# A two-slot plain scatter for expert outputs, with the routing weights applied at the reload

## The chip, the core and the metric

The kernel runs on one core of a Trainium2 chip. The core has five engines that run their own instruction streams and meet at semaphores: TensorE (PE, matrix multiplication; PEld is its loading of weights), VectorE (DVE), ScalarE (ACT), GpSimd (POOL) and SyncE (SP, which here only issues transfers). Sixteen DMA engines move the data between the chip's main memory (DRAM) and the on-chip memory; POOL issues the indirect transfers (those whose rows are picked by an index), SP nearly all others. The metric is the device time of the whole program in microseconds (us).

## What is computed

A graph layer with attention over 50,000 edges updates 3,125 node rows of 256 float32 values. A feed-forward layer with six experts follows, in which each node uses its two best experts. The change touches the second layer alone:

```
h1 = relu(features @ expert_w1[e] + expert_b1[e])      # 256 -> 256, for each of 6 experts
h2 = relu(h1 @ expert_w2[e] + expert_b2[e])
expert_out = h2 @ expert_w3[e] + expert_b3[e]
sel = take_along_axis(expert_out, top_i)               # the two experts of each node
combined = sum(sel * routing_weights)                  # a softmax over the two best scores
x = x + combined
```

## The kernel before

The nodes lie in `NW` = 25 windows of 128 (the last has `TAIL` = 53). The first 1,040 us or so are the graph layer. From there `finish` and `choose` (DVE) normalize the nodes, score them and pick two experts for each node. POOL's `scatter` then writes each node's normalized row, with its six expert weights and its number beside it, into the two experts' lists in DRAM (`expert_rows`). Each list is cut into tiles of `TW` = 256 rows; there are `NT` = 30 tiles at most, and the loop always runs 30.

The tile loop is a pipeline over the engines, each in its own fixed order:

- SP, `load_expert(t)` and `load_rows_of(t)`: waits until tile t-4 is finished on DVE (semaphore `s_y`), then issues three weight matrices of 256 KB, two bias transfers and the tile's 264 KB of rows into one of `UT` = 4 buffers.
- PE, in the order `layer2(t)`, `turn(t+2)`, `layer1(t+1)`, `layer3(t)`. `turn` transposes a tile's rows (L1068) and needs all the tile's transfers; `layer1` and `layer2` are L1075, `layer3` is L1097; each layer is 8 matmul records in the trace.
- ACT copies the transposed rows out (L832) and applies bias and relu after layers 1 and 2 (L839, L847).
- DVE, `weigh_tile(t)`: adds the third bias (L1550), copies the node numbers into an index (L1553), and multiplies each row by its weight for this expert (L1556). It waits for layer 3 and for `s_added`.
- POOL, `add_tile(t)`: two indirect transfers (L609) that add the tile's rows onto `result` in DRAM. `result` starts as a copy of the node rows (SP, L472 to L474). As adds onto one row must not overlap, POOL waits for each tile's two adds to land before it goes on.

```
with pool.Fori(0, NT // 2) as i:
    for v in range(2):
        add_tile(2 * i + v, v)
        pool.wait_ge(s_add[v], 16 * TB * i + 16 * TB)
        pool.sem_inc(s_added, 1)
```

`s_added` starts at 2, so DVE may work on tile t when the adds of tile t-2 have landed. At the end SP copies `result` to the output, DRAM to DRAM (L505). At the start ACT's queue loads small constants, among them the biases; SP's loads the edges and the nodes.

Of the kernel before, what the change touches and what calls it, by code (L numbers as in the profile page):

```python
# [16 lines left out]
P = 128  # L17
# [46 lines left out]
TILE_DMAS = 6  # L64
UT = 4
NTP = -(-(NT + 2) // UT) * UT
# [4 lines left out]
def bass_gnn_moe(nc, x, src, dst, edge_attr, gnn_W, a_src, a_dst, edge_W, edge_b, gnn_bias,  # L71
# [3 lines left out]
    with ctx:  # L75
# [14 lines left out]
        result = nc.dram_tensor("result", (NODES + TW, C), F32).ap()  # L90
# [112 lines left out]
        b3_tile, at = carve(at, [P, UT, C])  # L203
# [4 lines left out]
        y_out, at = carve(at, [P, 2 * TB, C])  # L208
        assert at <= ring_end
        pad_rows, at = carve(ring_end, [P, TB, ROW])  # L210
# [32 lines left out]
        b12_tile = sb("b12_tile", [P, UT, 4])  # L243
# [8 lines left out]
        node_idx = sb("node_idx", [P, 2, TB], I32)  # L252
# [105 lines left out]
        s_add = sems("s_add", 2)  # L358
        s_added = sem("s_added")
        s_out = sem("s_out")  # L360
# [34 lines left out]
        def _(sp):  # L395
# [76 lines left out]
            sp.dma_start(result[0:(NW - 1) * P, :].rearrange("(w p) c -> p w c", p=P), xs[:, 0:NW - 1, :]).then_inc(s_pads, 16)  # L472
            sp.dma_start(result[(NW - 1) * P:NODES, :], xs[0:TAIL, NW - 1, :]).then_inc(s_pads, 16)
            sp.dma_start(result[NODES:NODES + TW, :].rearrange("(j p) c -> p j c", p=P), pad_rows[:, :, H:ROW]).then_inc(s_pads, 16)  # L474
# [19 lines left out]
            sp.wait_ge(s_pads, 16 * (4 + NE))  # L494
# [15 lines left out]
        def _(pool):  # L510
# [47 lines left out]
            pool.wait_ge(s_wt2, 16 * (1 + 2 * NE + 4))  # L558
# [54 lines left out]
            with pool.Fori(0, NT // 2) as i:  # L613
                for v in range(2):
                    add_tile(2 * i + v, v)
                    pool.wait_ge(s_add[v], 16 * TB * i + 16 * TB)
# [4 lines left out]
        def _(act):  # L621
# [3 lines left out]
            with nc.allow_non_contiguous_dma("small weight columns"):  # L625
# [134 lines left out]
            act.wait_ge(s_wt2, 16 * (1 + 2 * NE + 4))  # L760
# [73 lines left out]
            def layer1(t, u, v):  # L834
                act.wait_ge(s_l1, t + 3)
                act.wait_ge(s_l2, t + 1)
                act.sem_inc(s_gate_act, 1)
                for m in range(2):
                    a = act.activation(hT1[:, v, m * TW:(m + 1) * TW], bank[v][:, m * TW:(m + 1) * TW], ACT.Relu, bias=b12_tile[:, u, m:m + 1])  # L839
                a.then_inc(s_h1, 1)  # L840

            def layer2(t, u, v):
                act.wait_ge(s_l2, t + 3)
# [746 lines left out]
```

## Time and profile before

| | before |
|---|---|
| median of 3 runs | 1470.63 us (1470.38 to 1473.19) |
| span of the profiled execution | 1475.2 us |
| PE busy | 1005.0 us, 68% |
| DVE busy | 902.6 us, 61% |
| POOL busy | 675.2 us, 46% |
| ACT busy | 525.1 us, 36% |
| mean granted PE clock | 0.709 of full speed |

The profile is of one execution, and its span is the only time that is given for that execution; it lies 4.6 us above the median of the timed runs. Busy shares are means over stages with different limits: the graph layer fills most of the span, and the tile loop with its end is about the last 270 us. Trace times below are microseconds from the start of the span.

### The profile page before, as it was taken

To read this page: it belongs to the slowest core of one execution; us is meant where nothing else is said; L and a number is where in the kernel's file an instruction comes from. 1 tells how busy PE (TensorE), PEld (TensorE's weight loads), DVE (VectorE), ACT (ScalarE), POOL (GpSimd) and SP (SyncE) were. 2 spreads that over 40 slices of the span, in tenths; PEclk is the share of its full clock that TensorE was granted. 3 is DMA by queue.
4 is the path that set the end of the run, shared out by engine and by line. 5 is a ranking of instruction groups with operands and counts; after the bars stand their busy time and mean duration, and the time that the engine had idled before them with its cause. 6 is when DMAs were issued, how large, how long until landed. Compare 5 with 4: busy or idle time off the path is not lost. (4 is left out here: it accounts for less than half of the span.)

```text
span 1475.2 us, 27829 instructions
## 1 busy us (share of the span) xinstructions
PE 1005.0 (68%) x3954; PEld 588.6 (40%) x3955; DVE 902.6 (61%) x2131; ACT 525.1 (36%) x1427; POOL 675.2 (46%) x822
## 2 busy tenths in 40 slices
PE   0865777777778787777307999999553038877771
PEld 0443333333333333333205555555332027666661
DVE  1667666676676766667798999999855301111110
ACT  0232233333333333333207777777322112322220
POOL 1001777777777777777502122222005634343342
PEclk9888555555555555555558999999655569999996
DMA  4211788888888888888207888888003647867665
GB/s 124 63 51 55 229 248 247 247 244 246 249 248 246 243 249 250 249 244 243 86 0 219 237 240 240 237 238 239 14 0 119 194 146 182 206 162 177 172 177 128
DMA packets 181662, 272.53 MB, mean 185 GB/s; under 512 B 31702, under 2 KB 109383, under 8 KB 181578
## 3 DMA queue, kind: packets, MB, share of 16 engines
q1 hardware_dynamic: 144010, 195.84, 42.2%
q0 software_dynamic: 32160, 75.93, 21.8%
q10 hardware_dynamic: 5472, 0.55, 0.3%
q14 instruction: 16, 0.13, 0.0%
q8 instruction: 4, 0.07, 0.0%
HBM read 185.26 MB, written 90.11 MB: 187 GB/s over the span
## 5 line engine op out<-in xcount | busy, mean ns | idle before, releaser
L547 POOL DMA_INDIRECT arena<-node_tab,idx x440 | 423.6, 963 | 119.2 <-issue 113.0
L973 PE MATMUL banks<-big,hotT 128*128 x1320 | 324.2, 416 | 17.0 <-DVE hotT L1271 10.0
L1019 PE MATMUL banks<-msg,prod 128*128 128x264 f32 x880 | 235.4, 407 | 27.9 <-DVE msg L1366 27.9
L1283 DVE TENSOR_REDUCE sums<-prod 128x16 f32<-128x544 f32 x220 | 158.4, 720 | 125.8 <-ACT prod L699 124.3
L973 PEld LDWEIGHTS banks<-big,hotT 128*128 128x128 bf16 x1320 | 162.8, 130 | 166.3 <-issue 110.7
L963 PE MATMUL banks<-we_T,ea_T 24*128 24x256 bf16 x442 | 126.3, 385 | 116.1 <-DMA ea_T<-ea_log 94.2
L1019 PEld LDWEIGHTS banks<-msg,prod 128*128 128x128 f32 x880 | 150.8, 191 | 112.4 <-issue 97.1
L573 POOL COPY big<-run 128x264 f32 x110 | 59.0, 536 | 261.6 <-DVE run L1381 154.4
L699 ACT ACTIVATE prod<-arena 128x16 f32<-128x16 f32 x220 | 50.9, 232 | 338.5 <-DMA arena<-node_tab,idx 326.8
L609 POOL DMA_INDIRECT result<-arena,node_idx x60 | 93.8, 1563 | 168.4 <-issue 83.5
L1550 DVE TENSOR_TENSOR arena<-banks,arena 128x512 f32<-128x512 f32 x30 | 20.8, 692 | 242.3 <-POOLq L617 143.7
L1276 DVE TENSOR_TENSOR prod<-renc,banks 128x528 f32<-128x528 f32 x220 | 154.9, 704 | 17.7 <-issue 15.2
L693 ACT ACTIVATE renc<-banks 128x512 f32<-128x512 f32 x221 | 132.0, 597 | 72.5 <-DVE prod L1276 55.3
L1366 DVE TENSOR_TENSOR msg<-arena,alpha 128x512 f32<-128x512 f32 x220 | 152.5, 694 | 0.0
L1075 PE MATMUL banks<-arena 128*128 128x256 f32 x488 | 128.9, 412 | 1.2 <-ACT arena L839 1.2
L963 PEld LDWEIGHTS banks<-we_T,ea_T 24*128 24x128 bf16 x442 | 28.6, 99 | 214.8 <-issue 214.8
L1381 DVE SCALAR_TENSOR_TENSOR run<-run,keep,banks 128x264 f32<-128x264 f32 x220 | 108.2, 492 | 2.0 <-PE banks L1019 1.9
L1075 PEld LDWEIGHTS banks<-arena 128*128 128x128 f32 x488 | 100.5, 212 | 16.3 <-issue 1.8
L1068 PE MATMUL banks<-ident,arena 128*128 128x128 f32 x128 | 24.5, 325 | 95.0 <-DMA arena<-expert_rows 94.9
L534 POOL COPY idx<-src_col 128x4 int32 (+1 forms) x111 | 25.1, 227 | 134.5 <-DMA node_tab<-hf 133.9
L737 ACT ACTIVATE key<-iota_free,drel_col 128x128 f32<-128x128 f32 x220 | 74.6, 386 | 0.0
L1287 DVE SCALAR_TENSOR_TENSOR alpha<-sums 128x16 f32 x220 | 55.4, 252 | 31.4
(263 smaller groups left out, 1057.3 us busy)
## 6 DMA issues: line engine op xcount, KB each, us to landing
row_log<-arena SPq DMA_DIRECT2D x220, 272.0 KB, 4.1
arena<-row_log SPq DMA_DIRECT2D x220, 272.0 KB, 3.1
arena<-in_L_ffn_expert_w_dram SPq DMA_DIRECT2D x96, 256.0 KB, 3.8
drel_b<-drel_log SPq DMA_DIRECT2D x112, 128.0 KB
arena<-expert_rows SPq DMA_DIRECT2D x32, 264.0 KB, 3.8
arena<-node_tab,idx POOLq DMA_INDIRECT x440
arena<-in_L_ffn_expert_b_dram SPq DMA_DIRECT2D x32, 128.0 KB, 4.2
node_tab<-hf SPq DMA_DIRECT2D x25, 136.0 KB, 1.7
```

Of the source, the lines that this page charges most:

```text
L547: pool.indirect_dma_start(out=gath[:, u, j, :], out_offset=None, in_=node_tab[:, :], in_offset=bass.IndirectOffsetOnAxis(ap=idx[:, p, c:c ...
L609: pool.indirect_dma_start(out=result[:, :], out_offset=bass.IndirectOffsetOnAxis(ap=node_idx[:, v, j:j + 1], axis=0), in_=y_out[:, v * TB ...
L693: act.activation(renc[:, v, :, :, 0:D], bank[4 + v].rearrange("p (j h d) -> p j h d", j=2, h=H), ACT.Relu).then_inc(s_relu, 1)
L737: a = act.activation(distance[:, j, :], iota_free[:, 0:P], ACT.Abs, bias=flat(drel_col[:, ds(k, 1), j:j + 1]), scale=-1.0)
L963: t = mm(bank[4 + v][:, j * C:(j + 1) * C], ea_T[:, u // 2, v, j * P:(j + 1) * P], we_T[:, :], start=True, stop=True)
L973: t = mm(bank[2 * v + j][:, 0:CA], hotT[:, u, j * P:(j + 1) * P], flat(h_parts[:, ds(w, 1), s, :]), start=s == 0, stop=s == 2)
L1019: t = mm(bank[v][:, 0:ROW], hot[:, v, j, 0:P], msg[:, v, j, :], start=j == 0, stop=j == 1)
L1075: o = mm(out[:, m * TW:(m + 1) * TW], w_tile[:, u * 3 + n, kb, m * P:(m + 1) * P], rhs[:, kb * TW:(kb + 1) * TW], start=kb == 0, stop=kb == 1)
L1276: dve.tensor_tensor(prod[:, v, :, :, 0:D1], renc[:, v, :, :, :], banks[:, 2 * v:2 * v + 2, 0:CA].rearrange("p j (h d) -> p j h d", h=H), A ...
L1283: dve.tensor_reduce(sums[:, v, :, :], prod[:, v, :, :, :], AX.X, ALU.add).then_inc(s_sum, 1)
L1366: dve.tensor_tensor(msg[:, u % RU, :, H:ROW].rearrange("p j (h d) -> p j h d", h=H), gath[:, u, :, H:HALL].rearrange("p j (h d) -> p j h d ...
L1381: dve.scalar_tensor_tensor(run[:, v, :], run[:, (v - 1) % RU, :], keep[:, ds(k, 1)], bank[v][:, 0:ROW], ALU.mult, ALU.add).then_inc(s_acc, 1)
```

## The change

The tile's rows no longer go out weighted and added. DVE adds only the bias and writes the tile to one of four buffers. It also works out an index: a node's own number for its first choice, plus `YR` = 4,224 for its second (the second weight is stored with a minus sign, which marks it), and a spare row for padding. POOL writes the tile to `y_rows`, plainly, two slots of `YR` rows. No two writes meet, so POOL, once it has sent tile t, waits only for tile t-2. When all tiles are out, SP reloads both slots in ten transfers, DVE multiplies each by its weight (`mix`) and adds it onto the node rows in the on-chip memory, and SP stores these to the output in five.

With that, the copy that prepares `result` is gone; the third biases of all experts are loaded once, at the start on ACT's queue (`b3_all`), and the first two are read in place by ACT (a register load in each `layer1` and `layer2`), so that a tile has four transfers in place of six. POOL's loop is written out. `choose` gains two small operations.

```diff
-TILE_DMAS = 6
+TILE_DMAS = 4
...
             sp.wait_ge(s_xn2, NG + 1)
-            sp.dma_start(result[0:(NW - 1) * P, :].rearrange("(w p) c -> p w c", p=P), xs[:, 0:NW - 1, :]).then_inc(s_pads, 16)
-            sp.dma_start(result[(NW - 1) * P:NODES, :], xs[0:TAIL, NW - 1, :]).then_inc(s_pads, 16)
...
-                sp.dma_start(b12_tile[:, u, :], flat(eb12[:, ds(e, 1), :])).then_inc(s_tile[u], 16)
-                sp.dma_start(b3_tile[:, u, :], flat(expert_b3[ds(e, 1), :].partition_broadcast(P))).then_inc(s_tile[u], 16)
...
-            sp.wait_ge(s_added, 2 + NT)
-            sp.dma_start(out, result[0:NODES, :]).then_inc(s_out, 16)
-            sp.wait_ge(s_out, 16)
+            for v in range(UT):
+                sp.wait_ge(s_add[v], 16 * TB * (NT // UT + (v < NT % UT)))
+            for c in range(NW // YC):
+                for k, y in ((0, first_y), (1, second_y)):
+                    at_row = k * YR + c * YC * P
+                    sp.dma_start(y[:, c * YC:(c + 1) * YC, :],
+                                 y_rows[at_row:at_row + YC * P, :].rearrange("(w p) c -> p w c", p=P)).then_inc(s_yload[c], 16)
...
+            for c in range(NW // YC):
+                sp.wait_ge(s_total, c + 1)
+                sp.dma_start(out[c * YC * P:(c + 1) * YC * P, :].rearrange("(w p) c -> p w c", p=P),
+                             xs[:, c * YC:(c + 1) * YC, :]).then_inc(s_out, 16)
...
-            pool.sem_inc(s_added, 2)
-
-            def add_tile(t, v):
+            pool.sem_inc(s_added, UT)
+            for t in range(NT):
+                v = t % UT
+                pool.wait_ge(s_yidx, t + 1)
                 pool.wait_ge(s_y, t + UT + 1)
-                pool.sem_inc(s_gate_pool, 1)
                 for j in range(TB):
                     pool.indirect_dma_start(
-                        out=result[:, :], out_offset=bass.IndirectOffsetOnAxis(ap=node_idx[:, v, j:j + 1], axis=0),
-                        in_=y_out[:, v * TB + j, :], in_offset=None, compute_op=ALU.add).then_inc(s_add[v], 16)
...
+                        out=y_rows[:, :], out_offset=bass.IndirectOffsetOnAxis(ap=node_idx[:, v, j:j + 1], axis=0),
+                        in_=y_out[:, v * TB + j, :], in_offset=None).then_inc(s_add[v], 16)
+                if t >= 2:
+                    pool.wait_ge(s_add[(t - 2) % UT], 16 * TB * ((t - 2) // UT + 1))
                     pool.sem_inc(s_added, 1)
...
+            act.dma_start(flat(b3_all[:, :, :]), expert_b3.rearrange("e c -> (e c)").partition_broadcast(P)).then_inc(s_wt2, 16)
             act.dma_start(bias_b[:, :], gnn_bias.partition_broadcast(P)).then_inc(s_wt2, 16)
...
             def layer1(t, u, v):
+                e = act.value_load(tile_expert[0:1, ds(t, 1)], min_val=0, max_val=NE - 1)
                 act.wait_ge(s_l1, t + 3)
...
-                link(dve.tensor_tensor(r_g[4], r_g[2], r_g[3], ALU.mult))
+                link(dve.scalar_tensor_tensor(r_g[4], r_g[2], -1.0, r_g[3], ALU.mult, ALU.mult))
+                link(dve.tensor_tensor(mix[:, 1, ws], r_g[2], r_g[3], ALU.mult))
+                link(dve.tensor_copy(mix[:, 0, ws], r_g[3]))
...
+                dve.tensor_tensor(node_idx[:, u, :].unsqueeze(2), second_of[:, u, 0, :].unsqueeze(2), node, ALU.add).then_inc(s_yidx, 1)
                 dve.wait_ge(s_l3, t + 3)
-                dve.wait_ge(s_added, t + 1)
-                y = y_out[:, v * TB:(v + 1) * TB, :]
-                rows = rows_in[:, u * TB:(u + 1) * TB, :]
                 dve.tensor_tensor(y, bank[4 + v].rearrange("p (j c) -> p j c", j=TB),
-                                  b3_tile[:, u, :].unsqueeze(1).broadcast_to([P, TB, C]), ALU.add).then_inc(s_yb, 1)
...
-                for j in range(TB):
-                    o = dve.tensor_scalar(y[:, j, :], y[:, j, :], rows[:, j, ds(e, 1)], None, ALU.mult)
-                o.then_inc(s_y, 1)
+                                  b3_all[:, ds(e, 1), :].broadcast_to([P, TB, C]), ALU.add).then_inc(s_y, 1)
...
+            def total(c, ws, rows):
+                dve.wait_ge(s_yload[c], 32)
+                for k, y in ((0, first_y), (1, second_y)):
+                    for w in range(ws.start, ws.stop):
+                        m = dve.scalar_tensor_tensor(xs[rows, w, :], y[rows, w, :], mix[rows, k, w:w + 1], xs[rows, w, :], ALU.mult, ALU.add)
+                    link(m)
+                dve.sem_inc(s_total, 1)
```

POOL's stream, where the tiles' outputs leave. Before, this is its loop of two tiles; an index buffer and a pair of `y_out` rows belong to each of two slots, and each pair of transfers is followed by a wait for its own landing (`s_add0`, `s_add1`):

```order
L613 ISA
L609 DMA result<-arena,node_idx 3381x256 [waits s_y]
L609 DMA result<-arena,node_idx 3381x256
L616 ISA
L606 REGISTER_ALU [waits s_add0]
L609 DMA result<-arena,node_idx 3381x256 [waits s_y]
L609 DMA result<-arena,node_idx 3381x256
L613 REGISTER_ALU [waits s_add1]
```

Now the stream has no loop; these are tiles 0, 1, 3 and the start of 4, of 30 (`alpha` is the memory in which `y_out` now lies):

```order
L627 DMA y_rows<-alpha,node_idx 8448x256 [waits s_scat3,s_scat2,s_scat0,s_scat1,s_y,s_yidx]
L627 DMA y_rows<-alpha,node_idx 8448x256
L627 DMA y_rows<-alpha,node_idx 8448x256 [waits s_y,s_yidx]
...
L627 DMA y_rows<-alpha,node_idx 8448x256 [waits s_add0,s_y,s_yidx]
L627 DMA y_rows<-alpha,node_idx 8448x256
L627 DMA y_rows<-alpha,node_idx 8448x256 [waits s_add1,s_y,s_yidx]
```

The wait behind each tile for its own landing has become a wait, ahead of tile t, for that of tile t-3.

SP's stream, one tile of the loads in the loop, from its wait for DVE on. Before (`b_tile` is `b12_tile`; the third bias went to `b3_tile` in `arena`):

```order
L485 ISA [waits s_y]
L485 DMA arena<-in_L_ffn_expert_w_dram 128x2x256 x3
L486 ISA
L486 DMA b_tile<-eb 128x4
L487 ISA
L487 DMA arena<-in_L_ffn_expert_b_dram 128x256
L490 REGISTER_ALU
L490 TENSOR_LOAD tile_row
L490 ISA x2
L491 ISA
L491 DMA arena<-expert_rows 128x2x264
```

And now:

```order
L491 ISA [waits s_y]
L491 DMA arena<-in_L_ffn_expert_w_dram 128x2x256 x3
L494 REGISTER_ALU
L494 TENSOR_LOAD tile_row
L494 ISA x2
L495 ISA
L495 DMA arena<-expert_rows 128x2x264
```

The two bias transfers that stood between the weights and the rows are gone.

SP's stream at its end. Before, one transfer follows the loop:

```order
L490 ISA x2
L491 ISA
L491 DMA arena<-expert_rows 128x2x264
L498 REGISTER_ALU
L498 COMPARE_AND_BRANCH
L505 DMA out_dram<-result 64x12500 [waits s_tile3,s_tile2,s_added,s_tile1,s_tile0]
L75 UNCONDITIONAL_BRANCH [waits s_out]
```

Now the reload stands there (`big` and `arena` are the memory of the two slots), and the stores wait for DVE's sums (`s_total`):

```order
L502 COMPARE_AND_BRANCH
L513 DMA big<-y_rows 128x6x256 [waits s_add0,s_add1,s_tile3,s_add2,s_tile2,s_add3,s_tile1,s_tile0]
L513 DMA arena<-y_rows 128x6x256
...
L517 DMA big<-y_rows 53x256
L517 DMA arena<-y_rows 53x256
L520 DMA out_dram<-xs 128x6x256 [waits s_total] x4
L523 DMA out_dram<-xs 53x256 [waits s_total]
L77 UNCONDITIONAL_BRANCH [waits s_out]
```

Fifteen transfers stand in the place of one, and ten of them are issued with no wait between them.

## Rows read from the trace of the kernel before

**Rows 1.** The chain that ended last, in its last stretch: start, us, what.

```profile
1237.63 5.31 DMA result<-arena,node_idx
1243.86 1.55 POOL result L609
...
1458.12 1.55 POOL result L609
```

**Rows 2.** Waits from 1237 to 1452, who waited for whom: us, times, longest.

```profile
DVE arena L1550 <- POOLq L617: 143.7, 21, 7.7
...
PE banks L1068 <- DMA arena<-expert_rows: 43.7, 23, 3.4
```

**Rows 3.** Timeline of all engines, one tile's output to a later tile's rows.

```profile
1332.34 0.69 DVE L1550 TENSOR_TENSOR arena<-banks,arena 128x512 f32<-128x512 f32 x1 [6.88 <-POOLq L617]
...
1333.17 0.62 DVE L1556 TENSOR_SCALAR arena<-arena 128x256 f32<-128x256 f32 x2
...
1333.97 1.40 SPq L485 DMA_DIRECT2D arena<-in_L_ffn_expert_w_dram  x3
...
1335.52 0.50 SPq L486 DMA_DIRECT2D b_tile<-eb  x1
...
1337.48 0.38 SPq L491 DMA_DIRECT2D arena<-expert_rows  x1
...
1341.61 1.09 PE L1068 MATMUL banks<-ident,arena 128*128 128x128 f32 x4 [2.81 <-DMA arena<-expert_rows]
```

**Rows 4.** Timeline of PE in the loop's first tiles: start, us, what.

```profile
1209.90 1.97 PE L1075 MATMUL banks<-arena 128*128 128x256 f32 x8 [1.23 <-ACT arena L839]
...
1213.87 1.89 PE L1097 MATMUL banks<-arena 128*128 128x256 f32 x8
1215.59 1.89 PE L1075 MATMUL banks<-arena 128*128 128x256 f32 x8
...
1221.21 1.89 PE L1075 MATMUL banks<-arena 128*128 128x256 f32 x8
```

**Rows 5.** Timeline of SP at the end.

```profile
1462.07 0.61 SPq L505 DMA_DIRECT2D out_dram<-result  x1
```

**Rows 6.** DMA issues: out<-in, queue, count, KB, us to landing.

```profile
out_dram<-result SPq DMA_DIRECT2D x1, 3125.0 KB, 12.7
```

**Rows 7.** Waits in the first 90 us, DVE for the edges.

```profile
DVE arena L1156 <- DMA arena<-in_edge_attr_dram: 23.2, 1, 23.2
```

**Rows 8.** DMA throughput from 8 to 14, in 40 slices.

```profile
GB/s 22 24 30 22 28 22 29 23 29 29 22 21 21 21 21 21 22 22 29 17 21 21 22 23 22 22 22 22 23 29 22 22 22 22 21 21 21 21 29 22
```

**Rows 9.** Stretches: us, busy PE PEld DVE ACT POOL, PEclk, DMA share, GB/s.

```profile
1237.00:1300.00 63.00, 49.97 (x242) 42.19 (x240) 11.69 (x33) 19.56 (x44) 23.61 (x16) 1.00 0.83 201
...
1135.00:1145.00 10.00, 4.17 (x18) 2.11 (x16) 0.64 (x3) 2.83 (x7) 6.59 (x10) 0.67 1.03 341
```

**Rows 10.** Timeline of DVE in `choose`.

```profile
1105.79 0.17 DVE L1504 TENSOR_TENSOR big<-big,is_node 128x16 f32<-128x16 f32 x1
```

**Rows 11.** Timeline of POOL in `scatter`, while `result` is being filled.

```profile
1138.60 0.19 POOL L585 COPY place_idx<-place 128x2 int32 x1
...
1141.87 0.19 POOL L585 COPY place_idx<-place 128x2 int32 x1
```

**Rows 12.** POOL's scatter L589: ns min/median/max, first and last start; landing.

```profile
L589 POOL DMA_INDIRECT expert_rows<-run,place_idx x50: 966/970/1495, 1115.7 to 1196.5; - x50
...
DMA to landing us min/median/max: 2.4/3.0/6.7
```

**Rows 13.** Timeline of ACT beside PE, while PE had its data.

```profile
1214.22 0.84 ACT L839 ACTIVATE arena<-banks,b_tile 128x256 f32<-128x256 f32 x2 [0.84 <-PE banks L1075]
```

**Rows 14.** DMA throughput from 26 to 32, in 40 slices, as nodes load.

```profile
GB/s 355 307 348 314 300 321 355 321 307 335 335 335 321 314 321 328 341 294 287 369 348 328 287 321 341 321 328 307 348 294 253 164 62 21 20 20 20 41 20 20
```

**Rows 15.** Groups of DVE by line: busy us, mean ns, idle before.

```profile
L1381 DVE SCALAR_TENSOR_TENSOR run<-run,keep,banks 128x264 f32<-128x264 f32 x220 | 108.2, 492 | 2.0 <-PE banks L1019 1.9
```

**Rows 16.** Timeline of PE just after a wait of 3.47 us.

```profile
1227.45 3.62 PE L1075 MATMUL banks<-arena 128*128 128x256 f32 x8
```

More of the change, by code:

```diff
@@ L63 @@
 DUMP = SPARE + TW
-TILE_DMAS = 6
+TILE_DMAS = 4
 UT = 4
+YR = -(-(NODES + UT * TW) // P) * P
+YC = 6
 NTP = -(-(NT + 2) // UT) * UT
@@ L89, in bass_gnn_moe @@
         expert_rows = nc.dram_tensor("expert_rows", (DUMP + TOPK * P, ROW), F32).ap()
-        result = nc.dram_tensor("result", (NODES + TW, C), F32).ap()
+        y_rows = nc.dram_tensor("y_rows", (TOPK * YR, C), F32).ap()
         drel_log = nc.dram_tensor("drel_log", (NKP, EB), BF16).ap()
@@ L242, in bass_gnn_moe @@
         rden = sb("rden", [P, GW, H])
-        b12_tile = sb("b12_tile", [P, UT, 4])
+        b3_all = sb("b3_all", [P, NE, C])
         before = sb("before", [P, P])
@@ L251, in bass_gnn_moe @@
         place_idx = sb("place_idx", [P, RU, TOPK], I32)
-        node_idx = sb("node_idx", [P, 2, TB], I32)
+        node_idx = sb("node_idx", [P, UT, TB], I32)
+        mix = sb("mix", [P, TOPK, NW])
+        second_of = sb("second_of", [P, UT, 2, TB])
         tile_f = sb("tile_f", [1, 6, 8])
@@ L357, in bass_gnn_moe @@
         s_y = sem("s_y")
-        s_add = sems("s_add", 2)
+        s_yidx = sem("s_yidx")
+        s_add = sems("s_add", UT)
         s_added = sem("s_added")
+        s_yload = sems("s_yload", NW // YC + 1)
+        s_total = sem("s_total")
         s_out = sem("s_out")
@@ L838, in layer1 @@
                 for m in range(2):
-                    a = act.activation(hT1[:, v, m * TW:(m + 1) * TW], bank[v][:, m * TW:(m + 1) * TW], ACT.Relu, bias=b12_tile[:, u, m:m + 1])
+                    a = act.activation(hT1[:, v, m * TW:(m + 1) * TW], bank[v][:, m * TW:(m + 1) * TW], ACT.Relu, bias=flat(eb12[:, ds(e, 1), m:m + 1]))
                 a.then_inc(s_h1, 1)
             def layer2(t, u, v):
+                e = act.value_load(tile_expert[0:1, ds(t, 1)], min_val=0, max_val=NE - 1)
                 act.wait_ge(s_l2, t + 3)
@@ L846, in layer2 @@
                 for m in range(2):
-                    a = act.activation(hT2[:, v, m * TW:(m + 1) * TW], bank[2 + v][:, m * TW:(m + 1) * TW], ACT.Relu, bias=b12_tile[:, u, 2 + m:3 + m])
+                    a = act.activation(hT2[:, v, m * TW:(m + 1) * TW], bank[2 + v][:, m * TW:(m + 1) * TW], ACT.Relu, bias=flat(eb12[:, ds(e, 1), 2 + m:3 + m]))
                 a.then_inc(s_h2, 1)
@@ L1545, in weigh_tile @@
                 e = dve.value_load(tile_expert[0:1, ds(t, 1)], min_val=0, max_val=NE - 1)
+                rows = rows_in[:, u * TB:(u + 1) * TB, :]
+                weight = rows[:, :, ds(e, 1)]
+                node = rows[:, :, NODE_COL:NODE_COL + 1]
+                y = y_out[:, u * TB:(u + 1) * TB, :]
+                dve.wait_ge(s_Tt, t + 1)
+                dve.wait_ge(s_added, t + 1)
+                dve.tensor_scalar(second_of[:, u, 0, :].unsqueeze(2), weight, 0.0, float(YR), ALU.is_lt, ALU.mult).then_inc(s_yb, 1)
+                dve.tensor_scalar(second_of[:, u, 1, :].unsqueeze(2), node, float(NODES), float(u * TW), ALU.is_ge, ALU.mult).then_inc(s_yb, 1)
+                dve.wait_ge(s_yb, 3 * t + 2)
+                dve.tensor_tensor(second_of[:, u, 0, :].unsqueeze(2), second_of[:, u, 0, :].unsqueeze(2), second_of[:, u, 1, :].unsqueeze(2), ALU.add).then_inc(s_yb, 1)
+                dve.wait_ge(s_yb, 3 * t + 3)
+                dve.tensor_tensor(node_idx[:, u, :].unsqueeze(2), second_of[:, u, 0, :].unsqueeze(2), node, ALU.add).then_inc(s_yidx, 1)
                 dve.wait_ge(s_l3, t + 3)
-                dve.wait_ge(s_added, t + 1)
-                y = y_out[:, v * TB:(v + 1) * TB, :]
-                rows = rows_in[:, u * TB:(u + 1) * TB, :]
                 dve.tensor_tensor(y, bank[4 + v].rearrange("p (j c) -> p j c", j=TB),
-                                  b3_tile[:, u, :].unsqueeze(1).broadcast_to([P, TB, C]), ALU.add).then_inc(s_yb, 1)
-                dve.sem_inc(s_gate_dve, 1)
-                dve.tensor_copy(node_idx[:, v, :], rows[:, :, NODE_COL])
-                dve.wait_ge(s_yb, t + 1)
-                for j in range(TB):
-                    o = dve.tensor_scalar(y[:, j, :], y[:, j, :], rows[:, j, ds(e, 1)], None, ALU.mult)
-                o.then_inc(s_y, 1)
+                                  b3_all[:, ds(e, 1), :].broadcast_to([P, TB, C]), ALU.add).then_inc(s_y, 1)
             def tiles(i, n):
@@ L1564, in _ @@
             tiles(NT // UT, NT % UT)
+            def total(c, ws, rows):
+                dve.wait_ge(s_yload[c], 32)
+                for k, y in ((0, first_y), (1, second_y)):
+                    for w in range(ws.start, ws.stop):
+                        m = dve.scalar_tensor_tensor(xs[rows, w, :], y[rows, w, :], mix[rows, k, w:w + 1], xs[rows, w, :], ALU.mult, ALU.add)
+                    link(m)
+                dve.sem_inc(s_total, 1)
+            for c in range(NW // YC):
+                total(c, slice(c * YC, (c + 1) * YC), slice(0, P))
+            total(NW // YC, slice(NW - 1, NW), slice(0, TAIL))
 _INS = ["x", "src", "dst", "edge_attr_3", "L0_gnn_W", "L0_gnn_a_src", "L0_gnn_a_dst", "L0_gnn_edge_W",
```

26 lines of the change are left out of this document (14 added, 12 removed).

## Prediction

> **What bounds the kernel now.** I read the page first, then the chain of waits, then the waits and the timelines of the last 270 us, since all that the change touches lies there but for one load at the start. The end of the chain of waits is nothing but POOL's adds onto `result` and their landing [rows 1]. The reader is to see a ring with one tile in it: an add is issued, the landing takes 5.31 us, and only then does the next tile's add begin. From the second add of tile 2 (1237.63) to that of tile 29 (1458.12) are 27 tiles, 8.17 us each. The waits say the same from DVE's side: 143.7 us of the bias add's idle time ended with POOL's release [rows 2]. But PE also waited 43.7 us for tile rows, and the timeline shows why [rows 3]: DVE ends a tile at 1333.79, SP starts that buffer's new loads 0.18 us later, issues the rows 3.51 us after that, and PE turns the tile 4.13 us after their issue. That wait is part of the same ring while POOL holds DVE back; freed of POOL it is a ring of its own. Where PE had its data, in the first tiles, it started a `layer2` every 5.62 us (1215.59 to 1221.21), one pass of eight matmuls taking 1.72 us from start to start [rows 4]. After the last add come the copy to the output, issued at 1462.07 [rows 5] and landing 12.7 us later [rows 6], and 0.4 us to the end at 1475.2.
>
> **The change part by part.** The sum follows the time of the profiled execution.
>
> *The start, +2.3 us.* DVE's first real work waits 23.2 us for the edges [rows 7], and during that wait the DMA engines together move a steady 20 to 30 GB/s [rows 8]; in a plain stretch all sixteen move 341 GB/s [rows 9], a sixteenth of which is 21. So I take it that one engine carries the edges and is full. `b3_all` adds 128 copies of 6 KB, 0.79 MB, on ACT's queue in just that time. Spread over sixteen engines it costs each 2.3 us (0.79 MB at 341 GB/s). Bounds: nothing, if it slips into a gap, and 2.3. I take 2.3, as the throughput in the wait never falls. The Trainium skill ("DMA: Bandwidth & Descriptors", section "Why a DMA increments its semaphore by 16 and not by 1") says that a transfer's engine count is the largest number up to 16 that divides its slowest dimension: by it the 97-row edge loads run on one engine and the 128-partition broadcast on all, so the term is 2.3 and not nothing; the trace's 20 to 30 GB/s agrees.
>
> *`choose`, +0.4.* Two more linked operations of the size of 128x16, 0.17 us each [rows 10] and about 0.2 with the wait between them, stand ahead of the first scatter. The second `choose` is hidden behind POOL's scatter.
>
> *The copy into `result` that is gone, 0.* It moved 3.2 MB at 1135 to 1145, beside POOL's scatter. POOL's pace there was 3.27 us a window [rows 11], and 25 windows in 81 us is 3.3 over the whole scatter [rows 12], so nothing waited. Were that cover gone, it would be worth at most its 9.4 us.
>
> *The tile loop.* PE's floor is 5.62. What else could set the pace:
> - POOL: a plain scatter of this kind takes 0.97 us to issue and lands after a median of 3.0 [rows 12], against 1.55 and 5.31 for an add [rows 1]. Two issues and their pauses are some 3 us a tile, and two tiles may be under way. Not the bound.
> - DMA: 1.32 MB a tile in 5.7 us is 231 GB/s. With adds the queues were 83% busy at 201 GB/s; the plain stretch reached 341 [rows 9]. Not the bound, unless latency is.
> - ACT: two register loads per tile. ACT idles 0.84 us before `layer1`'s relu [rows 13], which covers one of the two; the other has a longer gap. If that cover were gone, at most the excess over 0.84 would count.
> - DVE: four tiny index operations (0.2 each), done while `layer3` runs; the two multiplications of 0.31 leave the path.
> - The loads: from the end of `layer3(t)` to `turn(t+4)` PE has one whole tile and one pass to do, 5.62 + 1.72 = 7.34 us. In that time come DVE's bias add (0.1 + 0.69), SP's start (0.18), SP's issues and the landing (4.13) [rows 3]. SP's issues took 3.51; the two bias transfers take out 0.50 and a like amount, with their pauses about 1.2, so 2.3 are left. Sum 7.4, which asks for a tile of 5.7. With SP's old 3.5 it is 8.6, or 6.9 a tile.
>
> Both ends, 5.62 and 6.9, stay in the range; I take 5.75, because the row of the removed issues is the nearer one and less traffic should not make landing slower.
>
> *Placing it.* `layer2(0)` started at 1209.90 [rows 4], so now 1212.6. Then 29 tiles of 5.75, 166.8: 1379.4. To the end of `layer3(29)` 5.86 (1213.87 + 1.89 - 1209.90): 1385.2. DVE 0.8: 1386.0. POOL's waking, two issues and landing, an estimate of 0.5 + 2.2 + 2.1 and 0.2 for SP to see it: 1391.0. The last add landed for SP at 1462.07, so the loop gives 71.1 us.
>
> *The end.* Two slots of 3.2 MB are read; loading the nodes ran at about 325 GB/s [rows 14], so 19.7 us. The stores are 3.2 MB at 341, 9.4. They follow the loads in SP's queue, so they add. The old copy took 12.7, 3.3 more than its 9.4: that fixed part and 0.6 of issue come once, since no load waits for another. Sum 33.0. DVE's 50 sums of 128x256 lie under it: at 0.49 each (the nearest row, 128x264 [rows 15]) a chunk of twelve is 5.9 us against 4.8 for its loading, which would put the end at 36.3; back to back they should be shorter, and the third store still runs while the last chunk is summed. Bounds 33.0 and 36.3. End: 1391.0 + 33.0 + 0.4 = 1424.4, against 1475.2, that is -50.8. That execution was 4.6 us above the median of the runs, so I take the difference from the median: 1470.6 - 50.8 = **1420 us**.
>
> **The rivals.**
> - *The loads set the pace.* Speaking for it: PE's 43.7 us of waits. At 6.9 a tile, 29 x 1.15 = 33 more: 1453. At the middle, 6.3, 1436. Against it: two of SP's issues are gone. The chance is 0.25.
> - *The transfers at the end don't overlap.* If each of fifteen pays its own 3.3 us, 46 more: 1466. Against it, 341 GB/s came about in a stretch of many transfers [rows 9]. The Trainium skill ("DMA: Bandwidth & Descriptors", sections "Anatomy of one DMA" and "Rules for kernel authors") gives each about 2.0 us and advises at least 1 MiB apiece; these are 0.79 MB, and 14 x 2.0 would give 1448. The rows speak for overlap, since SP issues ten without a wait. With DVE as the bound it is 1423. Chance of 5 us or more: 0.10.
> - *Slower: the low clock.* After a wait of 3.5 us a pass of eight took 3.62 us in place of 1.89 [rows 16]; a tile at that clock lasts about 10.8. If PE stayed there, 29 x 5.05 = 146 more: 1566. It decides where the mean tile exceeds 7.5 us (51 us over 29 tiles), a third of the tiles at the low level. Against it: the granted clock was 1.00, the 2.4 GHz level, from 1237 to 1300, with tiles of 8 us [rows 9]. Chance 0.03.
> - *The change doesn't do what it says:* plain scatters hold POOL as long as adds did. Then the loop stays at 8.17 and the longer end (33.0 for 13) and the start are added: about 1493. The landing of 3.0 and two tiles under way speak against it. Chance 0.02.
> - *Better than forecast:* the loop at PE's floor, nothing at the start, landing quicker, 1410 or less: 0.08.
>
> **How the numbers follow.** The forecast as told, 1412 to 1428, has 0.52. The range must leave out 2 in 10: from 1407, which takes in the floor case, to 1445, which takes in the loads up to 6.6 us a tile and DVE as the bound at the end. Timings of this kernel tell 0.2% (3 us) from no change. Slower needs the low clock or the held POOL, 0.04 with what I have not thought of; within 0.2% only the transfers' case at its worst comes near, 0.02; faster has 0.94.
>
> **What the profile would show.** Right: `layer2` on PE every 5.6 to 6.0 us; DVE's bias add released by PE, no longer by POOL; rows issued 2.3 us after the weights; POOL's transfers 0.97 long; the edges' wait 2 us longer; the granted clock 1.0 in the loop; after the last landing some 20 us of loads above 300 GB/s, then stores. Wrong: PE waiting a microsecond or more for rows at every tile, passes of 3.6 us, gaps between chunks at the end with DVE or DMA idle, or any shift before 1200 beyond 3 us.

## The result, and the profile after

| | before | after |
|---|---|---|
| median | 1471.48 us (1470.38 to 1473.19, 4 runs) | 1424.36 us (1419.13 to 1424.95, 4 runs) |
| span of the profiled execution | 1475.2 us | 1422.5 us (its time: 1424.36) |

The ratio is 0.967, with a 95% interval of 0.9651 to 0.9689: 47 us faster. The forecast was 1420 with a range of 1407 to 1445.

The chain of waits of the changed kernel, at its end (start, us, what), which answers to [rows 1]:

```profile
1366.39 1.73 PE banks L1093 x8
1372.17 1.73 PE banks L1093 x8
1377.83 1.73 PE banks L1093 x8
1379.56 1.74 PE banks L1115 x8
1384.17 2.40 DMA y_rows<-alpha,node_idx
1387.20 6.67 DMA arena<-y_rows
1393.90 2.48 DVE xs L1594 x6
...
1411.74 2.48 DVE xs L1594 x6
```

Where POOL's adds stood there is now a pass of PE every 5.7 us, then one landing, the loads and DVE's sums. The waits from 1209 to 1385 (us, times, longest) answer to [rows 2]:

```profile
DVE alpha L1579 <- PE banks L1115: 127.7, 30, 11.2
POOL y_rows L627 <- DVE alpha L1579: 120.8, 30, 19.6
...
PE banks L1086 <- DMA arena<-expert_rows: 1.0, 1, 1.0
```

DVE's bias add waits for PE alone, POOL waits for DVE, and PE, which had waited 43.7 us for rows, waits once, for 1.0. The stretches (us, busy PE, PEld, DVE, ACT, POOL, granted clock, DMA share, GB/s) say that PE is the bound:

```profile
1240.00:1300.00 60.00, 60.00 (x298) 51.47 (x297) 13.24 (x54) 23.04 (x54) 21.31 (x22) 1.00 0.71 230
```

The ring of [rows 3] is shorter, as the timeline shows: SP issues a tile's rows (L495) 2.21 us after its weights (L491), where it took 3.51. With the bias add (0.8), SP's start (0.18) and a median landing of the rows of 3.9 us, the chain takes some 7.1 us. PE meanwhile does a tile and a pass, 5.73 + 1.73 = 7.5 us, so the rows come only a few tenths of a us ahead of their turn.

```profile
1370.86 1.40 SPq L491 DMA_DIRECT2D arena<-in_L_ffn_expert_w_dram  x3
...
1371.45 0.97 POOL L627 DMA_INDIRECT y_rows<-alpha,node_idx  x1 [3.43 <-DVE alpha L1579]
...
1373.07 0.37 SPq L495 DMA_DIRECT2D arena<-expert_rows  x1
```

POOL's transfer (ns min/median/max, first and last start; landing) answers to the plain scatter of [rows 12]:

```profile
L627 POOL DMA_INDIRECT y_rows<-alpha,node_idx x60: 963/967/972, 1216.7 to 1384.2; - x60
...
DMA to landing us min/median/max: 2.4/4.3/5.0
```

Two places are not as forecast. At the start, the wait for the edges [rows 7] did grow by 2.0 us, but the 440 indirect gathers behind it were quicker, 946 ns each (median) where the kernel before has 953. The gathers of before, then of after (ns min/median/max, first and last start):

```profile
L547 POOL DMA_INDIRECT arena<-node_tab,idx x440: 949/953/2302, 144.2 to 707.0; - x147
```

```profile
L565 POOL DMA_INDIRECT arena<-node_tab,idx x440: 942/946/5602, 142.9 to 706.4; - x147
```

(The one long gather is the first. What it takes longer in the changed kernel, 5.60 for 2.30 us, the index copy ahead of it takes less, 0.58 for 3.81.) From the second gather to the last it is 560.2 us before (146.78 to 707.0) and 557.6 after (148.82 to 706.4).

At the end the first load is issued at 1386.78, so the end takes 35.7 us to the span's 1422.5. DMA throughput from 1386.8 to 1422.5, in 40 slices of 0.9 us:

```profile
GB/s 0 75 260 386 352 357 360 350 350 349 350 347 349 346 350 348 347 345 351 348 353 337 181 363 322 356 349 328 352 350 125 73 351 351 147 24 24 24 24 2
```

This is some 350 GB/s, then a gap in which the last full store waits for DVE, then that store, and then four slices at 24, a trickle.

### The profile page after: what moved, and what is told of

Same layout as the page of the kernel before. It is cut to its first block and busy times, and to the rows that moved or that the text cites. A ratio compares the mean times of both kernels' runs of the same rounds, so it can differ in the third digit from the quotient of the medians.

```text
span 1422.5 us, 28074 instructions
## 1 busy us (share of the span) xinstructions
PE 992.8 (70%) x3954; PEld 579.7 (41%) x3955; DVE 920.4 (65%) x2215; ACT 523.2 (37%) x1427; POOL 636.7 (45%) x822
## 5 line engine op out<-in xcount | busy, mean ns | idle before, releaser
L991 PE MATMUL banks<-big,hotT 128*128 x1320 | 328.5, 420 | 18.8 <-DVE hotT L1289 14.0
L1384 DVE TENSOR_TENSOR msg<-arena,alpha 128x512 f32<-128x512 f32 x220 | 148.1, 673 | 0.0
L1093 PE MATMUL banks<-arena 128*128 128x256 f32 x488 | 116.7, 383 | 1.3 <-ACT arena L856 1.3
L627 POOL DMA_INDIRECT y_rows<-alpha,node_idx x60 | 58.1, 968 | 130.0 <-DVE alpha L1579 120.8
L1399 DVE SCALAR_TENSOR_TENSOR run<-run,keep,banks 128x264 f32<-128x264 f32 x220 | 103.8, 472 | 2.0 <-PE banks L1037 1.9
L1579 DVE TENSOR_TENSOR alpha<-banks,b_all 128x512 f32<-128x512 f32 x30 | 20.7, 691 | 127.7 <-PE banks L1115 127.7
L1093 PEld LDWEIGHTS banks<-arena 128*128 128x128 f32 x488 | 91.3, 192 | 13.0 <-issue 1.7
L552 POOL COPY idx<-src_col 128x4 int32 (+1 forms) x111 | 21.7, 196 | 136.8 <-DMA node_tab<-hf 136.1
L1289 DVE TENSOR_SCALAR hotT<-drel_b,iota_part 128x256 bf16<-128x256 bf16 x221 | 67.3, 304 | 0.0
```

The costliest lines, as they stand in the source:

```text
L991: t = mm(bank[2 * v + j][:, 0:CA], hotT[:, u, j * P:(j + 1) * P], flat(h_parts[:, ds(w, 1), s, :]), start=s == 0, stop=s == 2)
L1093: o = mm(out[:, m * TW:(m + 1) * TW], w_tile[:, u * 3 + n, kb, m * P:(m + 1) * P], rhs[:, kb * TW:(kb + 1) * TW], start=kb == 0, stop=kb == 1)
L1289: dve.tensor_scalar(hotT[:, u, :], drel_b[:, u // 2, u % 2, :], iota_part[:, 0:1], None, ALU.is_equal).then_inc(s_hot, 1)
L1384: dve.tensor_tensor(msg[:, u % RU, :, H:ROW].rearrange("p j (h d) -> p j h d", h=H), gath[:, u, :, H:HALL].rearrange("p j (h d) -> p j h d ...
L1399: dve.scalar_tensor_tensor(run[:, v, :], run[:, (v - 1) % RU, :], keep[:, ds(k, 1)], bank[v][:, 0:ROW], ALU.mult, ALU.add).then_inc(s_acc, 1)
```

## The experiments

Times are medians. Before, run beside them, had 1472.82 (e1 to e4), 1473.08 (e5 to e8) and 1474.54 (e9 to e12), so that kernels of different groups are best compared by ratio. "Period" is the time from the first `layer2` to the last over 29: 7.91 us before, 5.73 after.

| run | us | ratio (95%) | span | period | first `layer2` | end |
|---|---|---|---|---|---|---|
| e1_serial_plain | 1422.57 | 0.9659 (0.9628 to 0.9689) | 1422.8 | 5.72 | 1210.06 | |
| e2_bias_loads | 1438.08 | 0.9775 (0.975 to 0.9799) | 1435.5 | 6.20 | 1207.78 | |
| e3_before_two_fewer | 1464.36 | 0.9945 (0.9922 to 0.9968) | 1462.1 | 7.40 | 1211.80 | |
| e4_add_two_under_way | 1433.57 | 0.9737 (0.9711 to 0.9764) | 1434.4 | 5.93 | 1213.09 | 35.6 |
| e5_one_slot_summed | 1425.25 | 0.967 (0.9643 to 0.9696) | 1420.6 | | 1208.40 | 35.6 |
| e6_late_bias | 1421.05 | 0.965 (0.9625 to 0.9676) | 1419.0 | | 1206.31 | 36.1 |
| e7_copy_back | 1423.46 | 0.9661 (0.9639 to 0.9683) | 1422.0 | | 1209.88 | |
| e8_end_shared | 1419.08 | 0.9632 (0.961 to 0.9655) | 1418.8 | | 1206.03 | 35.5 |
| e9_tail_split | 1421.61 | 0.9648 (0.9628 to 0.9669) | 1419.2 | | | 32.2 |
| e10_late_bias_tail_split | 1417.35 | 0.9624 (0.9598 to 0.965) | 1413.1 | | | 32.2 |
| e11_last_tile_adds | 1429.99 | 0.9706 (0.9684 to 0.9729) | 1425.2 | | | 35.6 |
| e12_shared_end_tail_split | 1415.97 | 0.9609 (0.9588 to 0.9629) | 1412.6 | | | 30.5 |

By the times, of the eleven variants of the changed kernel (0.9651 to 0.9689) only e10, just, and e12 have intervals wholly below it, and e2 and e4 wholly above; those of the others overlap with it. What these others show is read from the stages of their traces. The end takes 35.5 to 36.1 us wherever the 53-row transfers are whole.

### Which half of the change frees the loop

**e1_serial_plain**: plain scatter, but one tile at a time, as before.

```diff
-            pool.sem_inc(s_added, UT)
+            pool.sem_inc(s_added, 2)
...
-                if t >= 2:
-                    pool.wait_ge(s_add[(t - 2) % UT], 16 * TB * ((t - 2) // UT + 1))
-                    pool.sem_inc(s_added, 1)
+                pool.wait_ge(s_add[v], 16 * TB * (t // UT + 1))
+                pool.sem_inc(s_added, 1)
```

> The changed kernel, with POOL again waiting for each tile's own two transfers to land before it goes on, and DVE held to two tiles ahead, as before; the transfers stay plain. Theory (the add itself was dear: 1.55 us to issue, 5 us to land): POOL's ring of waking, two issues of 0.97 and a landing of 2.4 to 4.3 us is 5.5 to 7 us a tile, so the loop goes from 5.73 to at most 7 and the time from 1424 to 1425 to 1460. Rival (the one tile in the ring was the cost, whatever the transfer): the loop stays near 8.2 us a tile and the time is 1495.

The period is the changed kernel's. (DVE's wait for `s_added`, which the diff of the change shows leaving its old place, now stands ahead of the index operations, so that DVE is held to two tiles ahead here.) The waits in the loop show POOL waiting for its own landing at nearly every tile, and DVE's index waiting for POOL, but not PE waiting for either:

```profile
POOL y_rows L627 <- DMA y_rows<-alpha,node_idx: 98.5, 28, 4.3
...
DVE second_of L1571 <- POOLq L631: 30.4, 27, 1.6
...
PE banks L1085 <- DMA arena<-expert_rows: 0.6, 2, 0.3
```

Two plain issues and a landing fit into a tile of 5.7 us, but with no room to spare: from tile 1 to tile 28 (1224.12 to 1378.73) POOL's own ring takes 5.73 us a tile, just what PE takes. So the plain transfer alone is enough at this pace of PE; that it would be at a quicker one is not shown.

**e4_add_two_under_way**: the reverse, two tiles under way, but each transfer accumulates into its slot, which is filled with zeros first.

```diff
+            for z in range(0, TOPK * YR, TW):
+                sp.dma_start(y_rows[z:z + TW, :].rearrange("(j p) c -> p j c", p=P), pad_rows[:, :, H:ROW]).then_inc(s_pads, 16)
...
-                        in_=y_out[:, v * TB + j, :], in_offset=None).then_inc(s_add[v], 16)
+                        in_=y_out[:, v * TB + j, :], in_offset=None, compute_op=ALU.add).then_inc(s_add[v], 16)
```

> The changed kernel with the scatter adding onto the two slots (filled with zeros beforehand beside POOL's first scatter), two tiles still under way. Theory (either half of the change frees the loop: POOL needs 2 x 1.55 us and pauses, some 4.5 us a tile): 5.7 to 6.5 us a tile, POOL's transfers 1.55 long, time 1424 to 1447. Rival (the add is dear enough by itself to hold the loop, through POOL or through the DMA engines): 7.5 to 8.2 us a tile, 1475 to 1495.

The period is 5.93, so this alone gets most of it too: either half frees the loop, and only both missing holds it. Of the 11.9 us that its span lies above the changed kernel's, 3.9 come ahead of the first `layer2` (it fills the slots there, and its gathers are the slow ones, see e11), some 5.6 in the 29 tiles, in which PE waits for rows ten times, 4.4 us in all, and 2.5 between the last `layer2` and the first load. What the add still costs the engines stands in one stretch, the DMA share at 0.88 for 0.71 and POOL at 31.48 for 21.31 us:

```profile
1240.00:1300.00 60.00, 58.65 (x287) 49.77 (x286) 12.82 (x50) 22.47 (x52) 31.48 (x22) 1.00 0.88 225
```

### The two bias loads

**e2_bias_loads**: the changed kernel with the two transfers per tile back in SP's loop; nothing reads what they bring.

```diff
-TILE_DMAS = 4
+TILE_DMAS = 6
...
+        b3_tile, at = carve(at, [P, UT, C])
...
+        b12_tile = sb("b12_tile", [P, UT, 4])
...
+                sp.dma_start(b12_tile[:, u, :], flat(eb12[:, ds(e, 1), :])).then_inc(s_tile[u], 16)
+                sp.dma_start(b3_tile[:, u, :], flat(expert_b3[ds(e, 1), :].partition_broadcast(P))).then_inc(s_tile[u], 16)
```

> The changed kernel with the two bias transfers put back between each tile's weights and rows on SP; what they load is not read. Theory (the ring of loads, from the bias add through SP to the rows' landing, has next to no slack at 5.73 us a tile): 1.2 us more of issue shows as 6.7 to 7.0 us a tile, PE waits about a microsecond for rows at every tile, and the time is 1452 to 1462. Rival (PE alone sets the pace and the loads are hidden): no change, 1424.

PE waits for rows again, and SP issues them 3.57 us after the weights. Waits of the loop, then SP's timeline:

```profile
PE banks L1090 <- DMA arena<-expert_rows: 12.9, 16, 1.3
```

```profile
1301.29 1.40 SPq L493 DMA_DIRECT2D arena<-in_L_ffn_expert_w_dram  x3
1302.84 0.52 SPq L494 DMA_DIRECT2D b_tile<-eb  x1
1303.54 0.48 SPq L495 DMA_DIRECT2D arena<-in_L_ffn_expert_b_dram  x1
1304.86 0.38 SPq L499 DMA_DIRECT2D arena<-expert_rows  x1
```

The mechanism is the rival's of the prediction, but the tile takes 6.20, not 6.9. The ring says why. From the end of `layer3(t)` to `turn(t+4)` PE does one tile and one pass; but that one tile has in it the stall at `turn(t+3)`, and a second stall stands at `turn(t+4)` itself. With w for their mean, 8.6 (the prediction's chain with SP's old issues) = 5.62 + w + 1.72 + w: w is 0.63 and the tile 6.25, as worked out after the result. In the trace the two are not alike: from 1258 on every second `turn` waits 0.8 to 1.3 us and the one between does not wait, as in these three:

```profile
1296.22 0.60 PE L1090 MATMUL banks<-ident,arena 128*128 128x128 f32 x4
...
1303.31 0.63 PE L1090 MATMUL banks<-ident,arena 128*128 128x128 f32 x4 [1.31 <-DMA arena<-expert_rows]
...
1308.96 0.60 PE L1090 MATMUL banks<-ident,arena 128*128 128x128 f32 x4
```

The prediction had put the whole excess on each tile. In time, 29 x (6.20 - 5.73) = 13.6, and the medians differ by 13.7 (by ratio 0.0105, 15 us).

**e3_before_two_fewer**: the kernel before, with only the two bias transfers gone (biases read in place, `b3_all` loaded at the start).

```diff
-TILE_DMAS = 6
+TILE_DMAS = 4
...
-                sp.dma_start(b12_tile[:, u, :], flat(eb12[:, ds(e, 1), :])).then_inc(s_tile[u], 16)
-                sp.dma_start(b3_tile[:, u, :], flat(expert_b3[ds(e, 1), :].partition_broadcast(P))).then_inc(s_tile[u], 16)
...
+            act.dma_start(flat(b3_all[:, :, :]), expert_b3.rearrange("e c -> (e c)").partition_broadcast(P)).then_inc(s_wt2, 16)
...
```

> The kernel before with the bias transfers alone taken out of the loop (the third biases loaded once at the start, the others read in place by ACT); adds as before. Theory (POOL's ring of adds sets the pace alone): the tile stays at 8.1 us and the time at 1471, within 4 us. Rival (the late rows are part of the ring): the tile falls by up to 1.2 us, and the time to about 1437.

The loads are worth 0.51 us a tile even under the old ring, and the time falls by 8 us, between what the theory and the rival said. The ring itself stands:

```profile
DVE arena L1550 <- POOLq L614: 148.0, 23, 8.0
```

The chain of waits shows where the gain lies. From the second add of tile 2 to that of tile 28 a tile takes 7.81 us here and 8.22 before. The landing of the second add, counted from its issue, is a mean of 4.87 us here and 5.26 before; the rest of the ring, POOL's waking and the first add's issue, is 2.95 and 2.96. So the ring is the same and its landing is shorter. What is left of the 0.51 a tile, some 4 us in all, comes ahead of tile 2's adds. Why the adds land sooner when the two loads are gone was not tested.

### The start

**e6_late_bias**: `b3_all` is loaded later on ACT's queue, where the edges have landed.

```diff
-            act.dma_start(flat(b3_all[:, :, :]), expert_b3.rearrange("e c -> (e c)").partition_broadcast(P)).then_inc(s_wt2, 16)
             act.dma_start(bias_b[:, :], gnn_bias.partition_broadcast(P)).then_inc(s_wt2, 16)
...
+            act.dma_start(flat(b3_all[:, :, :]), expert_b3.rearrange("e c -> (e c)").partition_broadcast(P)).then_inc(s_wt2, 16)
             act.wait_ge(s_var, 1)
```

> The changed kernel with the load of all third biases moved from the start of ACT's queue to just before the node statistics, some 40 us later, when the edges have landed. Theory (the load delays the one engine that carries the edges): DVE's wait for the edges goes from 25.2 back to 23.2 us, all that follows comes 2 us earlier, time 1422. Rival (the 2 us are caught up before the gathers end, or were chance): wait 23.2 but time 1424.

The wait for the edges, in the changed kernel and then in e6:

```profile
DVE arena L1174 <- DMA arena<-in_edge_attr_dram: 25.2, 1, 25.2
```

```profile
DVE arena L1174 <- DMA arena<-in_edge_attr_dram: 23.2, 1, 23.2
```

It is 23.2 us again, as in [rows 7], and the first `layer2` starts 2.9 us earlier. The start's term is real: in the nine kernels that have the load at the start the wait is 25.1 to 26.2 us, in the five that do not it is 22.6 to 23.2. The start of the first `layer2` alone would not show it so well, as it varies by 1.8 us between kernels that are alike up to there (1208.40 in e5, 1210.17 in e9).

**e7_copy_back**: the copy of the nodes into `result` is put back where it stood; nothing reads it.

```diff
+            sp.dma_start(result[0:(NW - 1) * P, :].rearrange("(w p) c -> p w c", p=P), xs[:, 0:NW - 1, :]).then_inc(s_pads, 16)
+            sp.dma_start(result[(NW - 1) * P:NODES, :], xs[0:TAIL, NW - 1, :]).then_inc(s_pads, 16)
+            sp.dma_start(result[NODES:NODES + TW, :].rearrange("(j p) c -> p j c", p=P), pad_rows[:, :, H:ROW]).then_inc(s_pads, 16)
...
```

> The changed kernel with the 3.2 MB copy of the nodes to DRAM put back beside POOL's first scatter; nothing reads it. Theory (POOL's issue paces that stage and covers the copy): same time, 1424, the first layer2 at 1209 to 1210. Rival (the copy delayed the scatter, and part of the gain is its absence): 3 to 9 us more, 1427 to 1433.

The first `layer2` starts at 1209.88, and in the changed kernel at 1209.19, which is within what one execution differs from another. The time is the same: the copy that is gone was worth nothing that these runs can tell.

**e11_last_tile_adds**: the changed kernel, in which the two transfers of tile 29 alone accumulate. This tile's transfers run some 680 us after the last gather.

```diff
-                        in_=y_out[:, v * TB + j, :], in_offset=None).then_inc(s_add[v], 16)
+                        in_=y_out[:, v * TB + j, :], in_offset=None,
+                        **({"compute_op": ALU.add} if t == NT - 1 else {})).then_inc(s_add[v], 16)
```

> The changed kernel, but the two transfers of the last tile (padding only, rows that nothing reads) accumulate; all others stay plain. Theory (an accumulating indirect transfer anywhere in the program makes every indirect gather's issue 953 ns instead of 946, 440 of them): gathers 952 to 954 ns, the last gather 2 to 3 us later, time 1426 to 1428. Rival (the 7 ns come from what the accumulating kernels have besides, such as many such transfers or where the program's code lies): gathers 946, time 1424 to 1425.5.

The gathers, all of them long over when the first accumulating transfer is issued:

```profile
L565 POOL DMA_INDIRECT arena<-node_tab,idx x440: 949/953/5577, 140.8 to 706.8; - x147
```

From the second (146.70) to the last (706.8) they take 560.1 us, as before (560.2) and in e4 (149.28 to 709.5, 560.2); all ten kernels without an accumulating transfer have a median of 946. So 2.5 us go with the mere presence of such a transfer in the program. How it acts on gathers that ran long before is not shown. The time, 1430, lies above the 1428 that was told at most. The timeline shows what had been left out: the two transfers stand on the path at the end of the loop, each 0.6 us longer and the second landing later,

```profile
1382.09 0.69 DVE L1580 TENSOR_TENSOR alpha<-banks,b_all 128x512 f32<-128x512 f32 x1 [4.17 <-PE banks L1116]
1383.62 1.61 POOL L627 DMA_INDIRECT y_rows<-alpha,node_idx  x1 [3.47 <-DVE alpha L1580]
1385.53 1.58 POOL L627 DMA_INDIRECT y_rows<-alpha,node_idx  x1 [0.30 <-issue]
1389.60 0.37 SPq L513 DMA_DIRECT2D big<-y_rows  x1
```

so that from DVE's add to the first load it is 7.51 us, where the changed kernel has 5.35 (1381.43 to 1386.78). 2.5 + 2.2 is 4.7. By ratio to before, e11 lies 0.0036 above the changed kernel, 5 us, though the two intervals overlap.

### The end

**e5_one_slot_summed**: DVE sums only the first slot, half its work; the second slot is loaded, but left out of the sum.

```diff
...
-                for k, y in ((0, first_y), (1, second_y)):
+                for k, y in ((0, first_y),):
...
```

> The changed kernel, in which DVE adds the first slot alone onto the nodes; the second is reloaded and left out of the sum, so DVE has 25 of its 50 sums at the end. Theory (at the end DVE's chunks of 5.0 us follow each other without a pause and outlast the loads): DVE now waits for each chunk, the last store starts 3 to 4 us earlier, and the time is 1420 to 1421. Rival (the 9.6 MB that the DMA engines move set the end): no change, 1424.

DVE issues its last sum at 1409.96 and not at 1414.86, it waits 2.0 us for each chunk, and the end still takes 35.6 us: DVE is not what bounds it here. The throughput over the end, in 40 slices, has no gap before the last store, and a longer trickle in its place:

```profile
GB/s 0 101 207 387 348 366 358 350 351 349 349 346 345 347 349 350 349 348 349 349 351 347 227 361 327 353 349 331 353 319 353 347 325 24 24 24 24 24 24 3
```

**e8_end_shared**: e6, and ACT weighs the second slot while DVE weighs the first and adds; chunks of 8, 8, 6 and 2 windows.

```diff
+                for w in range(ws.start, ws.stop):
+                    a = act.activation(second_y[rows, w, :], second_y[rows, w, :], ACT.Copy, scale=mix[rows, 1, w:w + 1])
...
+                link(dve.tensor_tensor(xs[rows, ws, :], xs[rows, ws, :], second_y[rows, ws, :], ALU.add))
...
```

> The late bias load, and a shared end: ACT multiplies the second slot by its weights in place, DVE multiplies and adds the first and then adds the second in one wide operation per chunk; the chunks are 8, 8, 6, 2 and 1 windows. Theory (DVE bounds the end, and the bias load the start): 2 us at the start and 3 to 4 at the end, 1418 to 1420. Rival (DMA bounds the end, the start is caught up): 1422 to 1424.

The end takes 35.5 us, near the 35.7 and 36.1 without the sharing; what e8 clearly gains is what e6 gained at the start.

**e9_tail_split**: the two loads and the store of the last 53 nodes each go as 48 and 5 rows.

```diff
-                sp.dma_start(y[0:TAIL, NW - 1, :], y_rows[at_row:at_row + TAIL, :]).then_inc(s_yload[NW // YC], 16)
+                for r0, r1 in ((0, 48), (48, TAIL)):
+                    sp.dma_start(y[r0:r1, NW - 1, :], y_rows[at_row + r0:at_row + r1, :]).then_inc(s_yload[NW // YC], 16)
...
-            sp.dma_start(out[(NW - 1) * P:NODES, :], xs[0:TAIL, NW - 1, :]).then_inc(s_out, 16)
+            for r0, r1 in ((0, 48), (48, TAIL)):
+                sp.dma_start(out[(NW - 1) * P + r0:(NW - 1) * P + r1, :], xs[r0:r1, NW - 1, :]).then_inc(s_out, 16)
...
```

> The changed kernel with each of the three transfers of the last 53 nodes (two loads, one store) split into 48 and 5 rows. Theory (one of the 16 DMA engines carries all of a 53-row transfer at 24 GB/s, 2.2 us each, and that engine's own queue is what ends last): the trickle of 4.5 us goes; the sums, which in the changed kernel run until 1415.3, are next, and the last full store lands some 4 us behind them, so the end takes 32.5 to 33.5 us instead of 35.7 and the time is 1421 to 1422, 2 to 4.5 us less. Rival (the 24 GB/s at the end is only the last stores' latency): end and time unchanged, 1424.

The trickle is gone, and with it 3.5 us of the end:

```profile
GB/s 0 116 99 383 384 324 361 356 346 354 347 350 346 346 349 349 351 349 346 349 347 349 350 347 342 326 388 380 387 387 386 387 302 1 0 244 347 338 115 0
```

What is left is a hole (302 1 0) in which the DMA engines wait for DVE's last chunk: DVE's path is the bound now, with 7.0 us to the first sum, 21.4 of sums and 3.7 from the last sum to the end. So three transfers of 53 rows, 1.7% of the bytes, had held one engine 2.2 us each (53 KB at 24 GB/s), and what else lay in that engine's queue came as much later. The Trainium skill ("DMA: Bandwidth & Descriptors", section "Why a DMA increments its semaphore by 16 and not by 1") says that the engine count is the largest number up to 16 that divides the slowest dimension: 53 is prime and gets one, 48 gets sixteen. The trace agrees: 24 GB/s in the trickle, near a sixteenth of the 350 to 387 in the full slices.

**e10_late_bias_tail_split** and **e12_shared_end_tail_split**: the split in e6 and in e8.

> The late bias load of e6_late_bias (its time 1421.1) with the same split. If the two gains add: 1418 to 1419. If the split is worth nothing: 1421.

> The shared end of e8_end_shared (late bias load, ScalarE weighs the second slot, chunks of 8, 8, 6 and 2 windows; its time 1419.1) with the same split. Theory (behind the one-engine trickle the end is bound by bytes: 9.6 MB at about 350 GB/s is 27.4 us, with some 4 us of issue and landing): end 31 to 32.5 us instead of 35.5, time 1415 to 1416.5. Rival (the split is worth nothing): 1419.

e10 has e9's end, 32.2. In e12, where ACT shares the weighing and the last chunk is small, the hole is all but closed and the end takes 30.5: the sharing, worth at most some tenths of a us in e8, is worth 1.7 once the one-engine transfers are out of its way. The throughput of e12's end:

```profile
GB/s 0 82 130 341 359 361 383 364 349 347 351 352 345 348 348 346 356 345 353 352 347 348 346 348 348 345 284 379 387 385 384 387 387 246 226 353 341 353 198 0
```

e12 has the lowest time here, 0.9609 of before (0.9588 to 0.9629). Its interval lies below that of the changed kernel; that it beats e10 is not certain by the times.

## Why the prediction came out right, point by point

- **The bound and its removal: right.** The ring of one add under way was the bound, and it is gone. The prediction did not say which half of the change does it. Either does: the plain transfer, if only just (e1), or two tiles under way (e4).
- **The tile loop: right.** Forecast 5.75, measured 5.73, with PE at a clock of 1.00, the 2.4 GHz level, from 1209 to 1380. The passes of 3.6 us of [rows 16] do not come back in the loop, and PE waits for rows once. The loads' chain was told for 7.4 us and takes some 7.1, so that PE and not the loads sets the pace, but by little.
- **The rival "the loads set the pace": right mechanism, wrong price.** With the old loads it takes 6.20 a tile and 13.7 us more (e2), where 6.9 and 33 were told; the excess is shared by two tiles. The chance of 0.25 and the top of the range, 6.6 a tile, rested on it, so the range was too wide above.
- **The start, +2.3: right, but given back.** The edges' wait is 2.0 longer, and without the load at the start the 2.0 are gone (e6). The reading behind it was not exact: [rows 8] ends at 14, and [rows 14] shows some 300 GB/s and more until 31, inside the same wait. Not foreseen: when no transfer of the program accumulates, the gathers are 7 ns quicker each, 2.6 us in all (e11 gives back 2.5). `layer2(0)` was told for 1212.6 and came at 1209.19, 3.4 earlier, part of which may be chance, as that start varies by 1.8 us.
- **The copy, 0: right** (e7).
- **Placing:** the first load was told for 1391.0 and came at 1386.78. Of these 4.2 us, 3.4 are the start and 29 x 0.02 = 0.6 the tile.
- **The end, 33.0 and 0.4 behind it: short by 2.3.** The step that failed is that all sixteen engines carry each byte. What was said of the edge loads, that one engine can carry a whole transfer, holds for 53 rows as well, and was not applied there. The bytes themselves were told too dear: they run at some 350 GB/s, not 325 and 341, and the end takes 30.5 us where the 53-row transfers no longer hold it and DVE hardly does (e12). So two errors partly cancel. The other bound, DVE at 36.3, was near the number for the wrong reason: e5 rules it out, and DVE's path takes 32.2 (e9). DVE's sums are 0.42 us apart back to back (2.5 for six, start to start), not 0.49. The rival of transfers that do not overlap falls: loads run at 350 GB/s one behind the other. (The 2.0 us a transfer that the prediction takes from the Trainium skill are measured there for transfers that GpSimd issues, and SP issues these.)
- **From span to median: the largest error.** The sum gave a span of 1424.4 and it was 1422.5, 1.9 less. But the 4.6 us then taken off, since the profiled execution of before lay above the median, took off too much: in every run whose span and time are both given the time is 1.8 to 2.5 us above the span, so that execution took some 1477, 6.6 above the median, by estimate; where it was longer than others is not known. Span and those 2 us would have given 1426.4 for 1424.36.
- **The number as a whole: in part luck.** The first load came 4.2 us early and the end took 2.3 us more, which leaves the span 1.9 off. The quicker gathers and the 53-row transfers were not foreseen, and it is chance that their effects nearly cancel.

## What to carry to other kernels

Here the indirect add onto shared rows made each tile wait for the one before. Where each writer can have a slot of its own, the same bytes can be written plainly and summed at the reload; that took the ring away here, and the sum was paid once, at some 350 GB/s. Before counting on such a gain, work out the next ring, with its stalls at both of its ends. In the stage that ends the program look for small transfers with an awkward number of rows: three of 53 rows cost 3.5 us here, and as long as they stood there, taking half of DVE's sums away saved nothing.

## What the runs showed that was not expected

- The gathers' 946 or 953 ns, by whether the program has an accumulating indirect transfer anywhere (e11, two transfers, some 680 us later): 2.5 us.
- An accumulating transfer takes 1.55 us to issue and 4.9 to land (median), a plain one of the same size 0.97 and 4.3; with adds the DMA engines' share is 0.88 at 225 GB/s, without 0.71 at 230 (e4 and after).
- A transfer of 53 rows runs at 24 GB/s beside transfers at 350 (e5, e9).
